# Half of the probability evacuations on ScalarE, and a fourth score bank for the last two heads

### Which function is being tuned?

```python
xn = _layernorm(x, axis=-1)                       # x: (4, 2048, 2048)
q = (xn @ Wq).reshape(Bsz, Tlen, 16, 128); k = xn @ Wk; v = xn @ Wv
scores = jnp.einsum('bihd,bjd->bhij', q, k) / jnp.sqrt(jnp.float32(D))
scores = jnp.where(causal, scores, -jnp.inf)
attn = jax.nn.softmax(scores, axis=-1)
out = jnp.einsum('bhij,bjd->bihd', attn, v).reshape(Bsz, Tlen, C) @ Wo + bo
ffn = (silu(xn @ w_gate.T) * (xn @ w_up.T)) @ w_down.T     # hidden size 8192
y = x + out + ffn
```

### What does the change do?

In stageB the copies of par 1 go to ScalarE (`E.copy`); those of par 0 stay on VectorE, and the value product waits for the last copy of both. The list of score banks gets psF as a fourth entry. It is used from unit 56 on, when the last query projection has been taken out of psF.

```diff
-        sc_banks = [psA, psB, psC]
+        sc_banks = [psA, psB, psC, psF]
+        sc_ring = [0, 1, 2]
         sc_war = {0: ("VE", 0), 1: ("VE", 0), 2: ("VE", 0)}
...
-                    bi = cidx % 3
+                    bi = sc_ring[cidx % len(sc_ring)]
...
             ve_evac_u = 0
+            ac_evac_u = 0
...
-                    wait("vector", "PE", last + LAG)
+                    eng, sem = (("vector", "VE") if par == 0 else ("scalar", "AC"))
+                    wait(eng, "PE", last + LAG)
...
-                    ev = emit_i("vector", lambda E, d=dst, s=srcp: E.tensor_copy(d, s), "VE")
-                    pstW[bank] = ("VE", ev)
-                    ve_evac_u = ev
+                    if par == 0:
+                        ev = emit_i("vector", lambda E, d=dst, s=srcp: E.tensor_copy(d, s), "VE")
+                        ve_evac_u = ev
+                    else:
+                        ev = emit_i("scalar", lambda E, d=dst, s=srcp: E.copy(d, s), "AC")
+                        ac_evac_u = ev
+                    pstW[bank] = (sem, ev)
...
             wait("tensor", "VE", ve_evac_u)
+            wait("tensor", "AC", ac_evac_u)
...
+            if u == 56 and 3 not in sc_ring:
+                sc_ring.append(3)
+                sc_war[3] = ("VE", ve_qf_evac[0])
```

### What does the profiler show before the change?

How to read it: one execution, slowest core, us unless ns; L and a number is a source line. 1 busy time by engine, 2 the same in 40 slices (tenths; PEclk the granted TensorE clock), 3 DMA queues, 4 the chain that set the end, 5 groups by cost and what they waited for, 6 DMA issues and landing times.

```text
span 2435.2 us, 27047 instructions; the slowest of 8 cores (2426.7 to 2435.2 us)
## 1 busy us (share of the span) xinstructions
PE 1997.0 (82%) x10113; PEld 942.2 (39%) x10113; DVE 854.9 (35%) x1548; ACT 400.7 (16%) x914; POOL 38.6 (2%) x77
## 2 busy tenths in 40 slices
PE   0435666667666667999999999999999999999998
PEld 0322333333333334444444444444444444444443
DVE  3564444444344442213213313322331332233133
ACT  3340423323324340000000000000000000000000
POOL 0000000000000000000000000000000000000000
PEclk9757788887888868999999999999999999999999
DMA  9221010010010004625325424523531552353253
GB/s 271 97 103 19 17 18 9 9 18 10 9 18 1 1 1 74 120 49 104 51 53 104 73 45 91 104 41 64 104 69 35 104 91 43 74 104 60 44 104 138
DMA packets 15197, 155.11 MB, mean 64 GB/s; under 512 B 1824, under 2 KB 1824, under 8 KB 4192
## 3 DMA queue, kind: packets, MB, share of 16 engines
q0 software_dynamic: 10176, 118.76, 27.3%
q1 hardware_dynamic: 3600, 25.20, 2.9%
q10 hardware_dynamic: 1296, 9.44, 1.2%
HBM read 263.49 MB, written 8.39 MB: 112 GB/s over the span
## 4 chain that ended last, share of the span: by engine, by line
PE 76%; DVE 12%; issue 7%; DMA 2%; ACT 2%; DVEq 0%; ACTq 0%; SPq 0%; POOLq 0%
PE psA L595 9%; PE psD L606 9%; PE psC L595 9%; PE psB L606 9%; PE psF L306 5%; PE psE L642 5%; PE psF L642 5%; PE psB L642 4%; PE psA L642 4%; DVE pool L458 3%; PE psA L528 2%; PE psD L469 2%; PE psB L528 2%; DVE stats L384 2%; PE psE L469 2%
## 5 line engine op out<-in xcount | busy, mean ns | idle before, releaser
L595 PE MATMUL psA<-xnT,pool 128*128 128x512 bf16 x1024 | 231.4, 379 | 27.2 <-DVE y_sb L657 26.2
L595 PE MATMUL psC<-xnT,pool 128*128 128x512 bf16 x1024 | 231.5, 379 | 0.0
L606 PE MATMUL psB<-xnT,pool 128*128 128x512 bf16 x1024 | 231.5, 379 | 0.0
L606 PE MATMUL psD<-xnT,pool 128*128 128x512 bf16 x1024 | 231.5, 379 | 0.0
L642 PE MATMUL psE<-pool,qT 128*128 128x512 bf16 x512 | 194.0, 379 | 17.6 <-DVE qT L622 17.3
L642 PE MATMUL psA<-pool,qT 128*128 128x512 bf16 x512 | 194.0, 379 | 0.0
L642 PE MATMUL psB<-pool,qT 128*128 128x512 bf16 x512 | 194.0, 379 | 0.0
L642 PE MATMUL psF<-pool,qT 128*128 128x512 bf16 x512 | 194.0, 379 | 0.0
L622 DVE TENSOR_TENSOR qT<-qT,psB 128x512 bf16<-128x512 bf16 x64 | 44.0, 688 | 418.8 <-PE psB L606 418.8
L622 DVE TENSOR_TENSOR qT<-qT,psD 128x512 bf16<-128x512 bf16 x64 | 44.0, 688 | 398.4 <-PE psD L606 398.4
L616 ACT ACTIVATE qT<-psA 128x512 bf16<-128x512 f32 x64 | 38.2, 597 | 860.4 <-PE psA L595 860.4
(11 more groups left out here) (86 smaller groups left out, 1945.4 us busy)
## 6 DMA issues: line engine op xcount, KB each, us to landing
pool<-wg_l POOLq DMA_DIRECT2D x16, 2048.0 KB, 16.5
pool<-wu_l POOLq DMA_DIRECT2D x16, 2048.0 KB, 26.9
pool<-wd_l POOLq DMA_DIRECT2D x16, 2048.0 KB, 14.3
xtS<-x SPq DMA_DIRECT2D x16, 1024.0 KB, 5.6
y_sb<-x_own ACTq DMA_DIRECT2D x8, 1024.0 KB, 43.4
pool<-wq_l POOLq DMA_DIRECT2D x16, 512.0 KB, 5.1
pool<-wo_l POOLq DMA_DIRECT2D x4, 2048.0 KB, 16.7
y<-y_sb SPq DMA_DIRECT2D x8, 1024.0 KB, 3.9
```

The source lines that it names most:

```text
L595: return E.matmul(gb[:, :], wg_sb[:, dc * 512 + hq * 128: dc * 512 + (hq + 1) * 128], xnT[:, dc * 1024 + th * 512: dc * 1024 + (th + 1) * ...
L606: return E.matmul(ub[:, :], wu_sb[:, dc * 512 + hq * 128: dc * 512 + (hq + 1) * 128], xnT[:, dc * 1024 + th * 512: dc * 1024 + (th + 1) * ...
```

### How long did it take before?

| | before |
|---|---|
| two timed runs | 2438.61 and 2765.74 us |
| profiled execution, its own time | 2436.85 us |
| its span (slowest core; all cores 2426.7 to 2435.2) | 2435.2 us |
| TensorE busy | 1997.0 us (82%) |
| VectorE busy | 854.9 us (35%) |
| ScalarE busy | 400.7 us (16%) |
| 600 to 700 us (attention): TensorE, VectorE, ScalarE busy | 65.21, 43.43, 35.77 us |
| mean granted TensorE clock, 600 to 700 us | 0.86 |
| mean granted TensorE clock, 960 to 1000 us | 1.00 |

### What was predicted before the run?

The prediction took attention to be bound by latency, not throughput: 29 us of longer waits over 16 heads, less at most 4 us from the fourth bank, gave 25 us on 2438.6 us, so 2463 us, range 2441 to 2482 us.

### Did it help?

New time over old: 1.0161, so slower.

The changed kernel takes 1.0161 times the time of the kernel before, with a 95% interval of 1.0117 to 1.0205. Five of its eleven runs took 2474.5 to 2475.6 us, against a median of 2438.2 us before, so the change costs about 37 us, or 1.5%.

What follows compares the result with a forecast made beforehand.

Steps and rivals of the forecast that it cites:

- Bound by latency, and the value product's wait ends with the last copy: Attention stage, about 230 to 935 us: no engine is full; TensorE's wait before a value product ends with psT's last copy.
- 1.8 us a head of longer waits for the copies: Attention heads: later last copies cost 0.7 us with four chunks, 0.5 three, 0.2 two, 0.4 one; 29 us for 16 heads.
- The sum: Whole kernel: longer waits in attention less the fourth bank's gain, 25 us on top of 2438.6 us.
- The fourth bank at 4 us at most: Last 8 of 64 units: ScalarE's 0.98 us wait for the second row maximum shortens, smaller units gain a little; 4 us at most.
- VectorE's relief: Attention: VectorE is busy 55 us less, but off the path, as it waits for TensorE afterwards.
- The counter-case, ScalarE as fast as VectorE, at 2434 us: Copies out of psT: ScalarE copies bf16 as fast as VectorE, only the overlap is left, ending at about 2434 us.
- The side-by-side copies of the two-chunk unit: Two-chunk units in attention: the two copies now overlap, which leaves about 0.2 us of added wait.

### Why was the prediction right in its direction and too small?

Forecast were 2463 us, 25 us more than before, in a range of 2441 to 2482 us. In five of eleven runs the kernel took 2474.5 to 2475.6 us, 37 us more; the others were longer, and the median of all, 2502.9 us, lies outside the range. The main cause of the slowdown is that ScalarE copies a PSUM tile of transposed probabilities more slowly than VectorE (1.01 us against 0.68 for 1024 columns), on the path to the value product. With those copies cut to 640 and 256 columns, so that they lasted as long as VectorE's (the other probabilities were left out of the result), the loss was gone: 2426.6 to 2428.0 us. Half of it or more came over TensorE's clock, for which the prediction had no term. That 2475 us still lies in the range is luck as far as this part goes.

- **Bound by latency, and the value product's wait ends with the last copy: right.** The idle time ahead of the value products grew from 73.3 to 97.4 us on core 0.
- **ScalarE takes about 1.05 us for 1024 columns and 0.60 for 512: right.** Measured were 1.01 and 0.59 us, against VectorE's 0.68 and 0.42. The estimate came from the slope between 256 and 512 columns. The Trainium skill, VectorE: DVE Perf Modes, section "The TRN2 errata — SBUF-src ops pay a fixed extra latency per instruction", has `172 + FD/Accel` cycles at 1.2 GHz for ScalarE from PSUM to SBUF. With one column a cycle that is an estimate of 1.00 and 0.57 us, and the trace agrees within 4%.
- **1.8 us a head of longer waits for the copies: the right path, somewhat too large.** In the first 13 heads the usual wait before the value product grew by 0.62 us in the four-chunk unit (forecast 0.7), 0.26 to 0.46 in the three-chunk unit (0.5), nothing in the two-chunk unit (0.2) and 0.28 in the one-chunk unit (0.4). With the copies on ScalarE and no fourth bank, TensorE stood idle 15.7 us more in these heads, 1.2 us a head; in the last three it was 5.5 us, 1.8 us a head. Yet the last three took 106.7 us against 106.6, since the granted clock was 0.77 there instead of 0.70.
- **The sum had no term for TensorE's clock: this is the step that failed.** It took every matmul as long as before. But the four-chunk value product, behind a wait of 1.56 us instead of 0.94, took 3.19 to 3.49 us instead of 1.91 in 12 of 16 cases, 18.5 us together. With the copies on ScalarE and no fourth bank, TensorE was busy 24.3 us more in the first 13 heads with the same matmuls. Filling the wait with six matmuls that compute nothing brought all 13 such units back to 1.91 us and the kernel to 2456 us. An extra VectorE copy in the kernel before, with ScalarE untouched, made the same wait (1.54 us) and also brought slow value products (9 of 16) and 2463.4 us.
- **The fourth bank at 4 us at most: mis-sized, and by luck the sum was hardly hurt.** Put in alone, it saved 11.3 us (2426.8 us). The forecast had priced waits, such as one of 0.98 us; the gain came from the clock, 0.84 instead of 0.70 in the last three heads, where the same matmuls kept TensorE busy 60.4 us instead of 71.4. Together with ScalarE's copies 3.1 us were left, in part because in those units the copies stand behind exponentials in ScalarE's queue. The forecast let nothing queue but in the one-chunk unit, at 0.4 us; with the bank that unit took 2.72 us from transposes to value product instead of 1.40. Copies as short as VectorE's still cost 4.6 us in the last three heads (99.9 us against 95.3).
- **VectorE's relief is worth nothing: right.** It was busy 52 us less (forecast 55; the mean times of its copies make 57), and the kernel was slower.
- **The counter-case, ScalarE as fast as VectorE, at 2434 us: the right direction.** With copies shortened to VectorE's duration the kernel took 2427 us. The side-by-side copies of the two-chunk unit helped as forecast (18.76 us against 19.37), and the first 13 heads gained 3.6 us in all; the last three gained 6.7 us, where the bank works mainly through the clock.

By terms, in core 0's traces: the first 13 heads lost 39.8 us and the last three gained 3.0. Filling the wait with idle matmuls gave back 18.5 of the 39.8 us and left 21.3. Busy and idle time put the clock's share at 24.3 us and the waits' at 15.7. The two accounts differ, as the filled wait is itself a little longer (1.46 us of matmuls and 0.27 us idle, against 1.56 us).

### What carries over to other kernels?

In a stage bound by latency, work moves well to an idle engine only if that engine finishes it as soon; compare the duration of the one last operation on both engines, not their busy shares. A wait that grows by 0.62 us on TensorE can cost three times that, when the matmuls behind it fall from 2.4 to 1.2 GHz (the four-chunk unit took 2.05 us longer on average): look at the mean duration of the same matmul before and after. It goes the other way too: the fourth bank's 11 us came from the clock, with TensorE's waits unchanged in sum.

### What was not expected of the hardware?

- The same wait had two outcomes. With an extra VectorE copy, after 1.54 to 1.68 us, the four-chunk value product took 1.91 us in 7 cases and 3.15 to 3.57 us in 9; in the changed kernel, after 1.31 to 1.57 us, 4 and 12. So the wait's length alone does not fix the clock that is granted behind it, while behind the 0.94 us of the kernel before it was 1.91 us in all 16. In two of the 4 fast cases the 32 transposes ahead of the wait were slow instead, at 3.67 and 3.69 us: the low clock had come earlier.
- Idle matmuls in a wait can pay: six of 128x512 in each of 13 units took 1.46 us each time and saved about 19 us.
- ScalarE's copy out of PSUM took 1014, 692, 591 and 378 ns for 1024, 640, 512 and 256 bf16 columns, some 0.83 ns a column over a fixed part of about 165 ns; VectorE's took 684 and 415 ns for 1024 and 512, 0.53 ns a column.
